# Five row buffers in the closing stage of a routed-expert kernel, with two tiles' rows summed before the residual arrives

## The diff under test

The closing stage gets a fifth row buffer. Buffer 1's second half and the whole of buffer 2 move into the upper end of `XR`, where the expert stage's block slots lay; for that the ring of 13 slots is turned round, so that the slots that are read last by number stand elsewhere, and three gathers (9, 12 and 15) get a wait on `s_Y`, until the block that had that place is through. The shared experts' float32 hidden values `h32s` move from `XR` to `W1`, and buffer 3 with them. `s_add` is now waited for with five buffers, so tile t needs tile t - 5.

VectorE's hand-written order changes at the start of the stage: the rows of tiles 0 and 1 are summed among themselves by `summed`, and batch 0's "norms" are run, both ahead of the wait for the residual; `taken` then adds each sum to `acc` in one instruction. The diff without the table, cut to its core:

```diff
-ROWS = 4
+ROWS = 5
...
-        h32s = cut(XR, NPROD * S, SH * S).rearrange("p (c t) -> p c t", c=SH)
...
+        OLDEST = (NBLK - XRING) % XRING
...
-        xg = [cut(XR, RING * D + r * XROW // 2, XROW // 2, F16) if r < XR_SLOTS else
-              cut(TR, (r - XR_SLOTS) * XROW // 2, XROW // 2, F16) for r in range(XRING)]
+        def slot_at(r):
+            return (r - OLDEST) % XRING
+        def from_end(r):
+            return NT * D - (slot_at(r) + 1) * XROW // 2
+        xg = [cut(XR, from_end(r), XROW // 2, F16) if slot_at(r) < XR_SLOTS else
+              cut(TR, (slot_at(r) - XR_SLOTS) * XROW // 2, XROW // 2, F16) for r in range(XRING)]
...
+        h32s = cut(W1, LISTS, SH * S).rearrange("p (c t) -> p c t", c=SH)
...
-        places = [[(GR, TOK // 2), (GR, TOK // 2 + H3)], [(GR, TOK // 2 + 2 * H3), (W1, LISTS)],
-                  [(W1, LISTS + H3), (W1, LISTS + 2 * H3)], [(W2, WHOLE), (W2, WHOLE + H3)]]
+        FREED = [NT * D - (i + 1) * H3 for i in range(3)]
+        places = [[(GR, TOK // 2), (GR, TOK // 2 + H3)], [(GR, TOK // 2 + 2 * H3), (XR, FREED[0])],
+                  [(XR, FREED[1]), (XR, FREED[2])], [(W1, LISTS + SH * S), (W1, LISTS + SH * S + H3)],
+                  [(W2, WHOLE), (W2, WHOLE + H3)]]
...
+        slots_of = [-(-(NT * D - at) // (XROW // 2)) for at in FREED]
...
+        FREED_AT = [TOPK // 2 * n for n in (3, 4, 5)]
...
                     for k in range(TOPK):
                         heard(TOPK * t + k)
+                        if TOPK * t + k in FREED_AT:
+                            eng.wait_ge(s_Y, NBLK - XRING + slots_of[FREED_AT.index(TOPK * t + k)])
                         eng.indirect_dma_start(
...
+                def summed(t):
+                    low_half, high_half = rows[t]
+                    eng.wait_ge(s_r[t], 16 * TOPK)
+                    eng.tensor_tensor(low_half, low_half, high_half, ALU.add).then_inc(s_sum, 1)
+                    for k in (1, 2):
+                        eng.wait_ge(s_sum, 3 * t + k)
+                        eng.tensor_tensor(low_half[:, 0:D], low_half[:, k * D:(k + 1) * D], low_half[:, 0:D], ALU.add).then_inc(s_sum, 1)
+                def taken(t):
+                    eng.wait_ge(s_sum, 3 * t + 3)
+                    eng.tensor_tensor(tile(t), rows[t][0][:, 0:D], tile(t), ALU.add).then_inc(s_add, 1)
...
                 eng.wait_ge(s_L, NBLK)
-                eng.wait_ge(s_acc, 16)
+                summed(0)
+                summed(1)
                 steps = attention(0)
                 run(steps["norms"])
-                routed(0)
+                eng.wait_ge(s_acc, 16)
+                taken(0)
+                taken(1)
                 run(steps["sums"])
...
                 run(steps["products"])
                 run(steps["units"])
-                routed(1)
                 run(steps["splits"])
                 routed(2)
```

More of the change, by code:

```diff
@@ L160, in build @@
         k32 = cut(W1, LISTS + 2 * TOPK * D, 2 * S).rearrange("p (c t) -> p c t", c=2)
+        h32s = cut(W1, LISTS, SH * S).rearrange("p (c t) -> p c t", c=SH)
+        assert SH * S <= 2 * TOPK * D
         kc32 = cut(W1, LISTS + 2 * TOPK * D + 2 * S, 2 * S).rearrange("p (c t) -> p c t", c=2)
@@ L186, in build @@
         H3 = TOPK // 2 * D
-        EARLY = 9
-        places = [[(GR, TOK // 2), (GR, TOK // 2 + H3)], [(GR, TOK // 2 + 2 * H3), (W1, LISTS)],
-                  [(W1, LISTS + H3), (W1, LISTS + 2 * H3)], [(W2, WHOLE), (W2, WHOLE + H3)]]
+        FREED = [NT * D - (i + 1) * H3 for i in range(3)]
+        places = [[(GR, TOK // 2), (GR, TOK // 2 + H3)], [(GR, TOK // 2 + 2 * H3), (XR, FREED[0])],
+                  [(XR, FREED[1]), (XR, FREED[2])], [(W1, LISTS + SH * S), (W1, LISTS + SH * S + H3)],
+                  [(W2, WHOLE), (W2, WHOLE + H3)]]
+        assert LISTS + SH * S + 2 * H3 <= LISTS + 2 * TOPK * D and len(places) == ROWS
+        assert FREED[2] >= NPROD * S
+        slots_of = [-(-(NT * D - at) // (XROW // 2)) for at in FREED]
         rows = [[cut(*place, H3) for place in two] for two in places]
@@ L500, in heard @@
                         eng.wait_ge(s_L, NBLK - 1)
-                    elif n == EARLY:
+                    elif n == 10:
                         eng.wait_ge(s_L, NBLK)
-                    elif n == 14:
+                    elif n == 15:
                         eng.wait_ge(s_sp, 4)
-                    elif n == 18:
+                    elif n == 20:
                         eng.wait_ge(s_nm, 1)
-                    elif n == 23:
+                    elif n == 24:
                         eng.wait_ge(s_ex, 2)
-                    elif n == 29:
+                    elif n == 31:
                         eng.wait_ge(s_sp, 8)
-                    elif n == 33:
+                    elif n == 35:
                         eng.wait_ge(s_nm, 2)
-                    elif n == 38:
+                    elif n == 40:
                         eng.wait_ge(s_ex, 4)
-                    elif n == 44:
+                    elif n == 49:
                         eng.wait_ge(s_sp, 12)
-                    elif n == 48:
+                    elif n == 54:
                         eng.wait_ge(s_nm, 3)
-                    elif n == 53:
+                    elif n == 59:
                         eng.wait_ge(s_ex, 6)
-                    elif n == 59:
+                    elif n == 67:
                         eng.wait_ge(s_sp, 16)
-                    elif n == 64:
+                    elif n == 72:
                         eng.wait_ge(s_nm, 4)
-                    elif n == 69:
+                    elif n == 77:
                         eng.wait_ge(s_ex, 8)
-                    elif n == 71:
+                    elif n == 79:
                         eng.wait_ge(s_o, 9)
-                    elif n == 76:
+                    elif n == 85:
                         eng.wait_ge(s_o, 12)
-                    elif n == 80:
+                    elif n == 88:
                         eng.wait_ge(s_o, 13)
-                    elif n == 82:
+                    elif n == 91:
                         eng.wait_ge(s_o, 14)
```

## The computation

```
xn  = layernorm(x)
out = x + attention(xn) + ffn(xn)

attention: q = xn Wq^T, kv = xn Wkv^T, per head fft; both spectra divided by their norm;
           kv summed over time (cumsum); product; inverse fft; times Wo^T
ffn:       mean of 2 shared experts + sum over the 6 best of 32 routed experts of
           gate * (relu(xn w1 + b1) w2 + b2)        (hidden width 176)
```

## Baseline

| what | us |
|---|---|
| median of 3 runs | 420.28 |
| lowest and highest | 418.06, 423.38 |
| the profiled execution | 418.43 |
| its span, first to last instruction | 416.6 |

### One profiled run, no edit

How to read it: one execution, slowest core, us unless ns; L and a number is a source line. 1 busy time by engine, 2 the same in 40 slices (tenths; PEclk the granted TensorE clock), 3 DMA queues, 4 the chain that set the end, 5 groups by cost and what they waited for, 6 DMA issues and landing times.

```text
span 416.6 us, 10797 instructions
## 1 busy us (share of the span) xinstructions
PE 361.6 (87%) x3710; PEld 292.8 (70%) x3710; DVE 317.8 (76%) x794; ACT 246.4 (59%) x561; POOL 243.0 (58%) x235
## 2 busy tenths in 40 slices
PE   4988896789989997999999999999699999999500
PEld 4334575678889996999999999994548575766300
DVE  3799976999998665777777777760499999999432
ACT  3487776889886667666666667676263636431000
POOL 0046016766676563565655555757777776777770
PEclk9989656999999998999999999999989999999855
DMA  7998753799898998567777655758633434243441
GB/s 228 305 251 231 232 140 87 186 269 280 294 208 159 260 181 197 174 177 225 228 229 225 184 176 168 195 162 255 216 91 98 132 100 138 79 122 103 122 127 46
DMA packets 53867, 75.82 MB, mean 182 GB/s; under 512 B 17525, under 2 KB 42135, under 8 KB 53751
## 3 DMA queue, kind: packets, MB, share of 16 engines
q1 hardware_dynamic: 38112, 40.87, 33.9%
q0 software_dynamic: 10704, 31.32, 27.7%
q10 hardware_dynamic: 4999, 2.94, 2.4%
HBM read 51.91 MB, written 23.20 MB: 180 GB/s over the span
## 4 chain that ended last, share of the span: by engine, by line
PE 52%; DVE 27%; DMA 9%; POOL 5%; issue 3%; ACT 2%; POOLq 0%; SPq 0%; ACTq 0%; DVEq 0%
PE ps L1245 14%; PE ps L1262 14%; DVE W L844 6%; PE ps L1219 5%; PE ps L1360 4%; PE ps L1204 3%; DMA W<-in_x 3%; DVE TR L943 3%; DMA XR<-xs_dram,token_of 3%; POOL W L542 3%; PE ps L1303 3%; DVE TR L934 2%; PE ps L1317 2%; PE ps L1129 2%; POOL GR L542 2%
## 5 line engine op out<-in xcount | busy, mean ns | idle before, releaser
L472 POOL DMA_INDIRECT XR<-xs_dram,token_of x100 | 101.1, 1011 | 84.7 <-issue 35.9
L1245 PE MATMUL ps<-TR,W 128*88 128x128 f16 x1524 | 108.8, 222 | 0.9 <-DVE TR L934 0.6
L1262 PE MATMUL ps<-W,TR 88*128 x762 | 104.6, 273 | 2.5 <-DVE TR L943 2.4
L1245 PEld LDWEIGHTS ps<-TR,W 128*88 x1524 | 102.5, 122 | 3.1 <-issue 0.8
L681 ACT ACTIVATE TR<-ps,b1s 88x128 f32<-88x128 f32 x254 | 78.7, 361 | 24.8 <-PE ps L1245 23.5
L1262 PEld LDWEIGHTS ps<-W,TR 88*128 88x128 f16 x762 | 69.1, 98 | 11.1 <-issue 2.2
L934 DVE COPY TR<-ps 128x512 f16<-128x512 f16 x127 | 53.2, 419 | 27.9 <-PE ps L1219 27.9
L542 POOL DMA_INDIRECT W<-y_dram,row_of x60 | 61.2, 1020 | 19.3 <-issue 18.0
L691 ACT ACTIVATE XR<-ps,XR 128x256 f32<-128x256 f32 x100 | 47.5, 475 | 28.0 <-PE ps L1262 27.2
L943 DVE TENSOR_TENSOR TR<-TR 88x256 f16<-88x256 f32 x127 | 54.7, 431 | 4.3
L542 POOL DMA_INDIRECT GR<-y_dram,row_of x36 | 40.3, 1118 | 15.5 <-issue 8.0
(11 more groups left out here) (169 smaller groups left out, 520.5 us busy)
## 6 DMA issues: line engine op xcount, KB each, us to landing
y_dram<-XR SPq DMA_DIRECT2D x127, 128.0 KB
W<-in_w SPq DMA_DIRECT2D x30, 352.0 KB
XR<-in_x SPq DMA_DIRECT2D x4, 512.0 KB, 7.3
xs_dram<-SR ACTq DMA_DIRECT2D x1, 2048.0 KB, 15.2
y_dram<-in_x SPq DMA_DIRECT2D x4, 512.0 KB
W<-in_x SPq DMA_DIRECT2D x1, 2048.0 KB, 12.9
out<-W SPq DMA_DIRECT2D x16, 128.0 KB, 1.8
XR<-xs_dram,token_of POOLq DMA_INDIRECT x100, 4.1
```

Source lines behind the costliest of these rows:

```text
L472: eng.indirect_dma_start(out=xg[blk % XRING].bitcast(U16), out_offset=None, in_=xs_dram, in_offset=bass.IndirectOffsetOnAxis(ap=token_of[: ...
L1245: ins = eng.matmul(ps_h[blk % 3][:, m * P:(m + 1) * P], w1[m, k, part], xgT[:, r, x_part, :], start=(j == 0), stop=(j == 3 * KD - 1))
L1262: ins = eng.matmul(ps_y[blk % 3], h[:, r, m, :], w2[m, part], start=(j == 0), stop=(j == 5))
```

## Measured

Change in run time: -1.3%.

The changed kernel's median is 413.52 us (6 runs), the kernel before has 419.58 in the same comparison (6 runs); the ratio is 0.9865, 95% interval 0.9821 to 0.9908, so 1.35% faster, 5.7 us. One run of the changed kernel, 1221.88 us, and one of the kernel before, 423.38, are disturbed executions and stand outside the ratio; without the first the changed kernel's median is 412.94. The profiled execution took 412.94, its span is 411.1, against 418.43 and 416.6 before: 5.5 us less in either.

What follows compares the result with a forecast made beforehand. GpSimd's line of gathers was taken as the bound. From the profiled 418.43, minus 2.9 (waits) and 1.0 (stalls) gave 414.5; the same 3.9 off the median 420.28 gave 416.4, 0.9% faster, range 412.0 to 420.6.

Steps and rivals of the forecast that it cites:

- The bound: GpSimd's gathers from number 7 to the last set the end: 124.65 us of pace, stalls and waits.
- Waits on GpSimd: Gathers 30, 59 and 76 waited 0.52, 1.02 and 1.36 us beyond the gap; all three go, -2.9 us.
- New waits: Three gathers' waits on expert blocks and the five-buffer wait for tile t - 5 are already met: 0.
- VectorE's start: Sums of tiles 0 and 1 and norms precede the residual; VectorE saves about 4.7 us, none reaching the end.
- The stalls that go along: Gather stalls from the moved sums of tiles 0 and 1, 1.6 us, move along: between -1.6 and +0.4, taken as 0.
- The stalls in general: Gathers held by VectorE's work, 10.7 us in all, meet it at another phase: 9.7 left, -1.0 us.
- No change at the end: Rival: stalls of GpSimd's gathers rise to 13.6 and take back the waits' gain; 420.3 us on the median, chance 0.14.
- slower rival: Most VectorE sums meet a gather's start, stalls 17, +3.4 us: 421.9, or 423.7 on the median; chance 0.10.
- the moved sums stall nothing: Rival: no gather starts inside tile 0's and 1's moved sums, 1.6 us go; 414.8 on the median, chance 0.05.
- Half the stalls gone: Rival: more VectorE sums fall between gather starts, -2.9 - 5.4 us; 412.0 on the median, chance 0.14.

Runs made afterwards that it cites:

- old table: The changed kernel with the waits on TensorE back at gathers 59 and 76 instead of 67 and 85; 415.79 us, ratio 0.9953 to the kernel before.
- old order: The changed kernel with VectorE waiting for the residual first and adding up tiles 0 and 1 behind it, as before; 413.28 us, ratio 0.9882 to the kernel before.
- control: The changed kernel with only a bounds assertion added to the load of the used blocks' number; 411.79 us, ratio 0.9847 to the kernel before.
- order alone: The kernel before with only VectorE's new order, four row buffers and waits at their former gathers; 417.22 us, ratio 0.9960 to the kernel before.
- Thin sums: The changed kernel with additions of routed rows cut to 8 values, output incomplete; 405.83 us, ratio 0.9688 to the kernel before.
- the reductions: The changed kernel with tiles 2 to 15 summing each half by one single-input reduction over its rows; 407.09 us, ratio 0.9710 to the kernel before.

## Looking back

### Why the prediction was right, step by step

The forecast was 416.4, 0.9% less than before; measured were 413.52 and 1.35%. Direction and mechanism held; the forecast gain was a third short.

- **The bound.** Right for the changed kernel, whose chain is gathers alone from gather 7 on; the old table alone brings back 4.0 of the gain with VectorE's new order in place. For the kernel before it holds from gather 76 on: to that gather the chain comes through TensorE's last layers, which follow VectorE's steps. So its three waits were no three separate gains: in the old table those of gathers 30 and 59 are gone, and gather 76 still waits 1.36.
- **Waits on GpSimd, 2.9.** Right to 0.1: no wait is left. The split is not confirmed: five buffers alone were given 0.52, but with the later table and four buffers that wait costs 2.6, and with the new order and the old table gather 30's wait goes and gather 44 gets one. What one wait costs depends on the phase in which GpSimd comes to it.
- **New waits, 0.** Right: the gathers that wait on blocks or on tile t - 5 show the plain gap.
- **VectorE's start.** The steps lie where it was worked out: tile 1's sum at 294.62 (294.6 was said), the adds behind the norms at 298.92 (near 299). None of it reaches the end as VectorE's time, as said. Whether some of it does by way of the stalls is open: old order against control is 1.8 us of stretch, all stalls, from one trace each.
- **The stalls that go along, 0.** Inside its bounds of -1.6 to +0.4, but not at 0. In the new place the gathers at 283.81 and 299.26 pay 0.44 and 0.22, so 0.7, for the 1.6 that left: -0.9. The second sum held no gather: the one at 294.25 had started before it, the one at 295.51 starts in its last 0.07 us. That was luck of the phase. In the old table, with the same instructions up to there, a gather starts 0.17 us into the second sum and takes 1.60.
- **The stalls in general, -1.0.** The term that was mis-sized, together with the 0 for the moved sums: 8.5 measured, -2.2 in all. The moved sums make -0.9 of it. Gather 76 went from 2.87 to 1.47, so -1.4, where about half of 1.8 was credited; the rest cancels out. The prediction halved its credit because it took that stall for a draw of chance. With the wait in place it was none: it came back as 2.87 or 2.88 in three kernels (before, old table, order alone). Without the wait it did not go whole either, for the gathers then meet other instructions: from gather 59 on the stalls are 5.7 to 6.0 in those three kernels and 4.6 to 5.3 in the four with the new table, 1.0 less on the mean. So the credit for gather 76 was about right over the kernels, and most of what was missing came by the phase of the moved sums.
- **What is left.** 2.9 + 2.2 make the 5.1 to 5.2 of the stretch; the rest is 0.2 at its start, which other runs of the same instructions show as scatter, and 0.1 at its end.
- **The rivals.** No change at the end and slower both needed stalls of 13.6 or more; the largest seen in any of the kernels is 10.7. The 421.9 of the slower rival should read 421.8 (418.43 + 3.4). That the moved sums stall nothing is wrong by the 0.7 us. Half the stalls gone, 412.0 on the median, came nearer in time than the forecast, but the stalls fell by a fifth, not by half.
- **The rule weighed.** The Trainium skill, page "SBUF — State Buffer", section "Who interferes with whom", says that two SBUF inputs contend with a GpSimd instruction that reads SBUF, and that a tensor_reduce on this chip never contends. Thin sums and the reductions agree: stalls of 8.5 fall to 1.7 and 3.7. So do the running sums, which hold a gather with `TR` and none with `ps`. Its inference that a tensor_tensor leaves a DMA's descriptors alone does not fit these gathers, each of which a long addition holds for up to 0.8 us.

Left open: why the gap between two gathers is 0.30, and what inside a gather is held, were not tried. Nor is it settled which goes first when a gather and such an instruction start within 0.01 us: at 353.97 in the changed kernel the gather is held and takes 1.76, in three additions of other kernels it is not.

### What to carry to other kernels

When one engine only issues gathers and ends the chain, add up its line: plain pace, waits, and what each gather takes beyond its plain time; the last is a cost that another engine inflicts and that no waiting time shows. Look also at where the chain enters that line: a wait on another engine there can swallow what was gained ahead of it, as at gather 76 in the old table. A wait that lets an engine go in the midst of another's work is to be priced with the stall behind it; put where it is always met already, the wait went whole here, but of 1.9 us of stall only 1.0 on the mean, since the freed gathers meet other work. If the other engine's work can be written with one input instead of two, test that: here it was worth about as much again as the whole change (ratio 0.971 against 0.985), until VectorE itself became the bound.

### What the runs showed of the hardware

- A gather that starts while VectorE adds two operands of 768 float32 values a partition from SBUF ends 0.82 us behind that addition (77 of 84 gathers), so it takes up to 0.8 us longer. Where products, an instruction reading `ps` and an addition followed one another without a pause, it took 1.9 us longer (gather 76 in three kernels).
- A running sum with both operands in SBUF holds a gather too (1.13 to 1.91 where 0.945 is plain); the same one with its second operand in `ps` holds none of 65. A reduction, even of 2.8 us, holds none of 50.
- A reduction of 768 values a partition, three rows 1 KB apart, takes 1.03 us, one of 1536 values, six such rows, 2.81: 1.3 and 1.8 ns a value.
- The stretch of 89 gathers was the same to 0.04 us in the two profiled executions of the changed kernel and the control (119.47 and 119.43), though single gathers differ (gather 76 takes 1.47 in the one, gather 78 1.83 in the other), while the point at which the expert stage lets it start lies between 280.5 and 284.4 in the kernels' profiles.
